# Two PSUM banks for the scores and three for the exponentials in the first attention

## The edit

Bank 5 leaves the ring of S and joins that of X. All waits follow from the lengths of the two rings: S of unit i now waits for the maximum of unit i - 2 (before: i - 3), X of unit i for the exponential of unit i - 3 (before: i - 2). No instruction is added or left out. Bank 5 is used again by the second attention, after all of the first one's readers.

```diff
         SCORE_BANKS = {"L1": (0, 1), "L3": (0, 1)}
         OUT_BANKS = {"L1": (4, 5), "L3": (4, 5)}
-        L0_S, L0_X, L0_O = (0, 1, 5), (2, 3), 4
+        L0_S, L0_X, L0_O = (0, 1), (2, 3, 5), 4
```

## The program it belongs to

```python
attn = jnp.einsum('bhqd,bhdk->bhqk', q * scale, k)
attn = jnp.where(kv_mask[:, :, None, :], attn, -jnp.inf)
attn = jax.nn.softmax(attn, axis=-1)
mean = jnp.einsum('bhqk,bhkd->bhqd', attn, v)
ex2 = jnp.einsum('bhqk,bhkd->bhqd', attn, v * v)
std = jnp.sqrt(jax.nn.relu(ex2 - mean * mean))
out = (xn * std + mean) * mask.astype(x.dtype)
```

## Baseline

| | before |
| --- | --- |
| time, median of 3 runs | 1174.37 us (1172.15 to 1174.82) |
| time of the profiled execution | 1175.04 us |
| its span | 1173.2 us |
| TensorE matmuls busy in the span | 1062.5 us (91%) |
| VectorE busy | 727.7 us (62%) |
| ScalarE busy | 715.2 us (61%) |
| GpSimd busy | 317.5 us (27%) |
| S matmuls (line 1124), first to last start | 15.6 to 180.8 us |
| X matmuls (line 1133), first to last start | 25.2 to 194.7 us |
| 40 to 160 us: matmuls, VectorE, ScalarE busy | 106.63, 85.66, 82.32 us of 120 |

### Its profile

The page is one execution under the profiler, slowest core; times in us unless marked ns, Lnnn a source line. Parts: engine busy times, 40 slices in busy tenths (PEclk is TensorE's granted clock), DMA queues, the critical chain, the costliest instruction groups (busy, mean ns, idle before and its releaser), DMA issues.

```text
span 1173.2 us, 24063 instructions
## 1 busy us (share of the span) xinstructions
PE 1062.5 (91%) x8248; PEld 936.7 (80%) x8248; DVE 727.7 (62%) x1747; ACT 715.2 (61%) x2080; POOL 317.5 (27%) x440
## 2 busy tenths in 40 slices
PE   7998897789978999999998989999999989778788
PEld 5776675677758979999998868999998979667588
DVE  7777574667886645555555645555555585667773
ACT  2776765677884456666655546666665452689852
POOL 5232543756540012211111103111112112143311
PEclk9999899899999999999999999999999999899899
DMA  5211011011101021111001101011111110100100
GB/s 171 66 46 41 22 43 33 15 23 27 45 20 53 19 90 46 46 46 46 19 29 68 46 1 57 35 46 46 46 46 37 37 54 1 48 18 19 48 10 28
DMA packets 29853, 48.09 MB, mean 41 GB/s; under 512 B 6627, under 2 KB 20389, under 8 KB 29734
## 3 DMA queue, kind: packets, MB, share of 16 engines
q1 hardware_dynamic: 29638, 46.49, 12.7%
q10 hardware_dynamic: 96, 0.07, 0.0%
HBM read 36.54 MB, written 1.05 MB: 32 GB/s over the span
## 4 chain that ended last, share of the span: by engine, by line
PE 66%; DVE 12%; ACT 10%; issue 7%; POOL 2%; SPq 1%; DMA 1%; ACTq 0%; DVEq 0%; POOLq 0%
PE ps L764 14%; PE ps L765 14%; PE ps L766 14%; PE ps L1008 4%; PE ps L984 4%; PE ps L1146 3%; ACT pt L1270 2%; PE ps L993 2%; PE ps L909 2%; DVE nm L1806 2%; PE ps L1133 1%; PE ps L1124 1%; PE ps L932 1%; DVE nmax L1609 1%; POOL pt L1857 1%
## 5 line engine op out<-in xcount | busy, mean ns | idle before, releaser
L1857 POOL TENSOR_TENSOR pt<-pt,prec 128x256 f32<-128x256 f32 (+1 forms) x224 | 180.8, 808 | 628.2 <-DVE prec L1678 500.4
L1325 ACT ACTIVATE pt<-ps,nmax 128x129 f32<-128x129 f32 x256 | 92.1, 366 | 101.0 <-DVE nmax L1670 100.2
L764 PE MATMUL ps<-rs 128*128 128x256 f32 x480 | 142.8, 298 | 4.1 <-DVE rs L1692 2.8
L1471 DVE TENSOR_TENSOR rs<-wraw,rs 128x256 fp32r<-128x256 f32 (+2 forms) x116 | 68.8, 595 | 124.5 <-ACT rs L1201 124.1
L765 PE MATMUL ps<-rs 128*128 128x256 f32 x480 | 135.9, 283 | 0.0
L766 PE MATMUL ps<-rs 128*128 128x256 f32 x480 | 135.8, 283 | 0.0
L1270 ACT ACTIVATE pt<-ps,nmax 128x256 f32<-128x256 f32 (+1 forms) x256 | 105.1, 423 | 42.6 <-DVE nmax L1609 42.3
L764 PE MATMUL ps<-ht,rs 128*128 128x256 f32 (+1 forms) x304 | 107.6, 354 | 9.0 <-DVE ht L1521 3.0
L766 PE MATMUL ps<-ht,rs 128*128 128x256 f32 (+1 forms) x304 | 101.4, 333 | 0.0
L765 PE MATMUL ps<-ht,rs 128*128 128x256 f32 (+1 forms) x304 | 101.3, 333 | 0.0
L764 PEld LDWEIGHTS ps<-rs 128*128 128x128 f32 x480 | 91.8, 191 | 7.9 <-DVE rs L1692 4.8
(11 more groups left out here) (206 smaller groups left out, 2998.8 us busy)
## 6 DMA issues: line engine op xcount, KB each, us to landing
wraw<-in_packs SPq DMA_DIRECT2D x52, 512.0 KB, 3.8
rs<-rs SPq DMA_DIRECT2D x222, 32.0 KB, 1.9
bvr<-in_l2rows SPq DMA_DIRECT2D x16, 256.0 KB, 4.6
rs<-rs SPq DMA_DIRECT2D x96, 16.0 KB
row<-in_rows SPq DMA_DIRECT2D x2, 640.0 KB, 4.9
XH<-in_packs SPq DMA_DIRECT2D x2, 512.0 KB, 4.0
out<-X SPq DMA_DIRECT2D x4, 256.0 KB, 2.1
X<-in_x SPq DMA_DIRECT2D x3, 256.0 KB, 3.3
```

The source lines that it names most:

```text
L764: nc.tensor.matmul(dst, w[0], m[1], start=start, stop=False)
L1325: last = nc.scalar.activation(prob[:, g % PROBS, k * D:k * D + P + 1], ps[:, S_BANK + g % 2, k * D:k * D + P + 1], ACT.Exp, bias=nmax[:, g ...
L1471: last = nc.vector.tensor_tensor(dst[1], src, f32(dst[0]), ALU.subtract)
L1857: nc.gpsimd.tensor_tensor(pr, pr, prec[:, u % 4, 0:nh].unsqueeze(2).broadcast_to([P, nh, keys]), ALU.mult)\
```

## Timing with the edit

The kernel now needs 0.90% more time.

The change made the kernel slower: 1183.55 us against 1173.26 us in the same runs, a ratio of 1.0090 (95% interval 1.0065 to 1.0115), so about +10 us, just above the predicted range. In a second set of runs it took 1184.55 us, ratio 1.0089 (1.0074 to 1.0104). The instructions and their order are the same on every engine.

What follows compares the result with a forecast made beforehand. No engine full: the bound is how far in-order TensorE may run ahead of two readers, VectorE and ScalarE. X waits -4 us, S waits +6 us: 1174.4 + 2 = 1176.4 us, range 1169 to 1183.

Steps and rivals of the forecast that it cites:

- the predicted range: Whole kernel: 1169 to 1183 us around a forecast of 1176.4 us.
- The predicted slowdown of 2 us: Whole kernel: -4 + 6 = +2 us on 1174.4 us; slower by over 0.2% had chance 0.41.
- two guessed terms: First attention: 4 us gained at X waits for a free bank, 6 us lost at new S waits.
- the third score product (S) behind a run of other matmuls: After a lump such as PV, S at 137.32 would wait until about 138.3 for the first maximum, 1 us.
- In the 27 us that I read, S would newly wait some 2 us: One stretch of the first attention's trace: new S waits for VectorE with two banks, some 2 us.
- up to 16 us: First attention, 15 to 195 us: eight stretches like the one read, new S waits up to 16 us.
- with 6 us left over: First attention: most new S waits hide since TensorE meets later waits on the same VectorE; 6 us stays.
- the 10 of 16 assumed: First attention: of up to 16 us new S waits most hides, 6 us taken as what stays.
- The other term of the wrong size: X waits in the first attention: third bank gains 4 us in all, perhaps 2 at the largest wait.
- A faster kernel: About 1170 us if VectorE's backlog hid nearly all new S waits and X waits went; over 0.2% faster, chance 0.29.
- the 2.74 us wait of X: Largest X wait, ahead of X matmuls whose pair takes 0.80 instead of 0.40 us; third bank saves perhaps 2 us.

## Review

### Why the prediction was wrong

The main cause of the +10 us is the lost third score bank. With it three score products could lie in PSUM with their maxima not yet taken, without it two. The score products then waited for VectorE 25 times and 17.2 us instead of 4 times and 4.4 us, and with two score banks and two exponential banks, bank 5 idle, the kernel was as slow as the changed one or slower (1184.7 us, ratio 1.0117). With the maxima over half of the keys, which cuts one from 681 to 418 ns, the loss shrank from 10.3 to 5.4 us: it hangs on how soon VectorE hands a bank back.

The steps of the prediction:

- Nothing is added, only waits move, and VectorE is the slower reader with the longer interruptions: right. The predicted slowdown of 2 us, a small difference of two guessed terms, was right by sign alone.
- With two banks the third score product (S) behind a run of other matmuls was to wait 1 us for the first one's maximum: it waited 0.91 us. "In the 27 us that I read, S would newly wait some 2 us": the sixteen score products that start in the 27 us from 120 us on lost 2.0 us. Both right.
- The step that failed: the 2 us of that one stretch were taken eight times, "up to 16 us" of new waits. By the starts of the matmuls the new waits of the score products came to 23.1 us. The eight groups of sixteen lost 1.1 to 5.5 us each, and the one that was read lay near the lower end. It held neither the statistics of x, behind which one score product lost 3.7 us, nor the two weight subtractions on VectorE, 1.7 us each. The stretch that was read did not stand for the others, since VectorE's interruptions differ between them.
- Most of the new waits were to hide behind later waits for VectorE, with 6 us left over: 12.9 of the 23.1 us hid, 4.9 at score products that had waited before and 8.0 elsewhere (5.1 at the output transposes, 1.8 at P2, the product that turns the maxima, 1.1 at the projections), so 10.1 us stayed. The share, 56%, is near the 10 of 16 assumed, but that was luck: it was not worked out. A wait for VectorE hides only where TensorE would later have waited for the same work; before the change such waits at those places were 4.4 us (score products) and 10.7 us (5.1, 2.8 + 1.5, 1.3).
- The other term of the wrong size: the third exponential bank was to give 4 us. The time at these products, from the first score product to the last of them, fell by 1.3 us; by whole times the bank is worth 3.3 us, give or take 2.8. Waits of X, the products that ScalarE exponentiates, for ScalarE went from 3.2 to 2.3 us only. TensorE takes its matmuls in order, so a free bank is of no use while the score product ahead of it waits: ScalarE's own waits for these products grew from 12.2 to 28.4 us.
- A faster kernel was to come about if the slow clock after the 2.74 us wait of X went as well. At that place it shrank from 6.8 us (127.6 to 134.4) to 3.4 us (138.2 to 141.6), but it grew elsewhere. In the five stretches of 40 us from 0 to 200 us the granted clock had been 1.00, 1.00, 0.96, 0.91 and 0.96; after the change, in the seventh column:

```profile
0.00:40.00 40.00, 32.43 (x176) 26.38 (x177) 26.48 (x51) 15.33 (x28) 16.05 (x29) 0.91 0.52 161
40.00:80.00 40.00, 35.45 (x304) 28.01 (x307) 30.76 (x81) 27.86 (x51) 14.28 (x30) 1.00 0.11 26
80.00:120.00 40.00, 32.96 (x269) 25.48 (x262) 26.46 (x66) 23.52 (x43) 10.99 (x23) 0.91 0.18 48
120.00:160.00 40.00, 34.18 (x267) 25.99 (x265) 26.59 (x66) 28.04 (x50) 17.51 (x32) 0.96 0.09 22
160.00:200.00 40.00, 35.77 (x316) 28.33 (x317) 27.63 (x67) 26.01 (x49) 17.00 (x30) 1.00 0.15 44
```

The 0.96 of 160 to 200 us before the change lies behind the last X. From the first score product to the last X, 17.1 us ran at 1.2 instead of 2.4 GHz, where it had been 10.2 us (mean granted clock 0.95 and 0.97). The 6.9 us more cost TensorE some 3.5 us at most, so no more than that of the loss can stand as slower matmuls. With the maxima over half of the keys, two score banks took 5.1 us longer for this stage than three with the same 10.2 us of slow clock in both, so the clock is not the main cause.

The traces bear out the order in which TensorE works: behind a score product that waited 3.56 us stood an X whose bank was free, and ScalarE waited 4.16 us for it. The Trainium skill, "PSUM — Partial Sum Buffer", section "Engine vs sequencer instructions", says that matmuls start and complete in program order; the trace agrees.

In sum by the starts of the matmuls: +23.1 new at the score products, -12.9 hidden, -1.3 at the products X, +0.4 elsewhere, +9.2 us with rounding; predicted +16 - 10 - 4 = +2. The new waits were 7.1 us too small and the gain of the third exponential bank 2.7 us too large; 2.9 us more hid than was taken.

### What to carry to other kernels

When two rings of buffers feed two readers from one engine that works in order, look first at the ring whose reader is late most often: here a wait there stopped the other ring too, and the extra depth behind it stood idle. What one stretch of the trace shows is not to be multiplied before the other stretches are searched for longer interruptions of the same reader; here the largest single loss lay in one of those. Before a wait is written off as hidden, add up the later waits that it could replace, those of the same ring too. And sum delays from the starts of the instructions, since part of a wait can stand as busy time.

### What the runs showed of the hardware

One operation of the statistics on VectorE, two inputs in SBUF, takes 416 ns in the median of its eight in the changed kernel and took 1.53 us once, ahead of the longest wait of a score product, where GpSimd had begun a two-input operation 0.02 us earlier (1.28 us). The Trainium skill, "SBUF — State Buffer", section "Who interferes with whom", says that a VectorE instruction with two SBUF inputs contends with a GpSimd one that reads SBUF, and that the order of issue decides who is blocked; the trace agrees with 1.53 us against 0.42. That hold-up is a third of this wait of 3.56 us. In the same kernel with half maxima VectorE began this operation 0.02 us before GpSimd: it took 0.41 us, GpSimd's 1.53 us, and VectorE's next one, which normally takes 0.42 us, 1.38 us.

Halving the columns of a maximum took its time from 681 to 418 ns only: a straight line through the two leaves, as an estimate, 155 ns that do not depend on the columns.
